# First stage projecting raw rows with the deviation applied from PSUM, and another order in attention's first three steps

**Profile.** The page is one execution under the profiler, slowest core; times in us unless marked ns, Lnnn a source line. Parts: engine busy times, 40 slices in busy tenths (PEclk is TensorE's granted clock), DMA queues, the critical chain, the costliest instruction groups (busy, mean ns, idle before and its releaser), DMA issues.

```text
span 370.4 us, 8928 instructions
## 1 busy us (share of the span) xinstructions
PE 268.8 (73%) x3025; PEld 226.4 (61%) x3041; DVE 257.6 (70%) x688; ACT 189.6 (51%) x395; POOL 217.2 (59%) x199
## 2 busy tenths in 40 slices
PE   0557697657989899898640112599999998999891
PEld 0334465446767677676420000599999897999891
DVE  4997557947889989898748777654757748674530
ACT  0476435116686877867524000346847556584650
POOL 6996349334354554634007950334989898988753
PEclk9988699968999999999955555559999999999996
DMA  8990000630001010110117230104272756726222
GB/s 241 363 385 30 1 1 2 218 124 2 30 30 57 28 57 28 51 36 32 58 57 227 58 113 0 30 28 143 30 257 35 252 108 192 256 40 200 28 30 28
DMA packets 24922, 35.98 MB, mean 97 GB/s; under 512 B 2113, under 2 KB 19521, under 8 KB 24769
## 3 DMA queue, kind: packets, MB, share of 16 engines
q1 hardware_dynamic: 21824, 31.45, 24.9%
q0 software_dynamic: 3072, 4.20, 6.6%
HBM read 29.35 MB, written 6.29 MB: 96 GB/s over the span
## 4 chain that ended last, share of the span: by engine, by line
PE 55%; DVE 21%; issue 12%; POOL 5%; DMA 2%; ACT 1%; DVEq 1%; SPq 0%; ACTq 0%; POOLq 0%
PE bank L1553 10%; PE bank L1393 10%; PE bank L1545 7%; PE bank L1427 5%; PE bank L1404 5%; PE bank L1418 5%; DVE CTX L1141 4%; PE bank L1319 4%; PE bank L1500 3%; DVE CTX L1267 2%; POOL W2l L594 2%; POOL out L624 2%; DMA X<-in_x 2%; PE bank L1327 1%; PE bank L1310 1%
## 5 line engine op out<-in xcount | busy, mean ns | idle before, releaser
L550 POOL TENSOR_TENSOR X<-X,cf 128x512 f32<-128x512 f32 x16 | 16.6, 1039 | 55.9 <-DVE X L1024 45.5
L594 POOL TENSOR_TENSOR W2l<-V,W2h 128x1024 fp32r<-128x1024 f32 x16 | 42.1, 2632 | 1.0 <-ACT W2h L787 1.0
L732 ACT ACTIVATE Ebd<-X 32x512 f32<-32x512 f32 x64 | 40.0, 624 | 3.9 <-DVE X L1049 3.3
L624 POOL DMA_INDIRECT out<-CTX,IDX x16 | 32.8, 2051 | 13.3 <-DVE CTX L1267 11.2
L1545 PE MATMUL bank<-XETf,CTX 128*128 128x256 f32 x128 | 39.9, 394 | 0.0
L1545 PE MATMUL bank<-rounded,W1h 128*128 128x256 f32 x128 | 38.8, 385 | 0.0
L1553 PE MATMUL bank<-W2h,rounded 128*128 128x256 f32 x128 | 37.1, 290 | 1.8 <-POOL W2l L594 1.0
L1553 PE MATMUL bank<-W2l,rounded 128*128 128x256 f32 x128 | 36.0, 282 | 0.0
L1553 PE MATMUL bank<-W2h,HMl 128*128 128x256 f32 x128 | 36.0, 281 | 0.0
L1393 PE MATMUL bank<-rounded,XTh 128*128 128x512 f32 (+1 forms) x128 | 31.0, 366 | 4.4 <-ACT XTh L705 2.8
L1253 DVE TENSOR_TENSOR HMl<-bank,rounded 128x512 fp32r<-128x512 f32 x32 | 22.0, 690 | 17.1 <-ACT rounded L798 16.4
(11 more groups left out here) (209 smaller groups left out, 794.9 us busy)
## 6 DMA issues: line engine op xcount, KB each, us to landing
CTX<-in_w SPq DMA_DIRECT2D x16, 512.0 KB, 6.7
V<-in_w SPq DMA_DIRECT2D x8, 1024.0 KB, 5.6
CTX<-in_ctx SPq DMA_DIRECT2D x4, 1024.0 KB, 12.5
X<-in_x SPq DMA_DIRECT2D x4, 512.0 KB, 7.2
out<-RES SPq DMA_DIRECT2D x16, 128.0 KB, 1.7
x<-RES SPq DMA_DIRECT2D x16, 128.0 KB, 1.8
CTX<-in_b SPq DMA_DIRECT2D x1, 1024.0 KB, 8.8
V<-in_w_qkv SPq DMA_DIRECT2D x1, 768.0 KB, 13.3
```

The source lines that it names most:

```text
L594: nc.gpsimd.tensor_tensor(W2l[:, f, :], W2[:, j, f, :], W2h[:, f, :].bitcast(F32), ALU.subtract).then_inc(w2l_ready, 1)
L624: nc.gpsimd.indirect_dma_start(out[:, :], bass.IndirectOffsetOnAxis(ap=IDX[:, e, h:h + 1], axis=0), Y[:, j, h, :], None, compute_op=ALU.ad ...
L732: last = nc.scalar.activation(Ebd[own, :, b, :], ST[own, :, :], ACT.Copy)
```

**Timings so far.**

| what | us |
|---|---|
| median of 3 runs | 372.67 (372.28 to 375.13) |
| the profiled execution, time | 372.3 |
| the profiled execution, span | 370.4 |
| PE busy | 268.8 (73%) |
| DVE (VectorE) busy | 257.6 (70%) |
| ACT (ScalarE) busy | 189.6 (51%) |
| POOL (GpSimd) busy | 217.2 (59%) |

**Computes.**

```python
def reference(x, ctx, lens, ...):          # x (64,32,256), ctx (64,257,512)
    # cross attention: projection of the rows plus a depooled context
    h = rmsnorm(layernorm(x), g_res) @ W_in.T + b_in
    c = rmsnorm(ctx, g_init)[..., :256]    # scanned over patches, gathered by lens
    x = x + depool(c, lens) + h
    # self attention, 16 heads of 16
    xn = rmsnorm(layernorm(x), norm_w)
    q, k, v = (xn @ W.T + b for W, b in ((Wq, bq), (Wk, bk), (Wv, bv)))
    x = x + xn + softmax(causal(q @ k.T * scale)) @ v @ Wo.T + bo
    # 8 experts, each takes the 256 tokens with the highest gate
    x = x + experts(layernorm(x))
    return x
```

**Modification.** The first stage transposes and projects the raw rows. The mean is taken out of the columns of `w_in` once (a matmul with a constant matrix, `input_means`, and one subtraction), and the reciprocal deviation is applied when VectorE reads the product out of PSUM and adds the row (`projected`). `b_in`, split into three bfloat16 parts, is added by a small matmul into the bank of each context tile; GpSimd no longer adds it. Context tiles have banks of their own (4 and 5 for the first eight). Tiles go in the order 0 to 15, and the first rows, `cf`, `cols` and `w_in` are loaded earlier. The reciprocal roots for context tiles 8 to 15, and their gains and scalings, are placed after the norms of the first eight tiles. In attention's first three steps (`filling`) the next tile is turned ahead of the exponentials on ScalarE, and its low part is taken in the step before on VectorE.

```diff
+        b_in_parts = sb("b_in_parts", [P, D], BF16)
+        b_in_left = sb("b_in_left", [P, D])
...
+        early_banks = [bank[b] for b in (4, 5)]
+
+        def ctx_at(m):
+            return (m + H8) % NT
...
+        def filling(n):
+
+            return isinstance(n, int) and n < 3
...
-            for q in (2, 3):
+            rows_of(0)
+            sp.dma_start(cf[:, :], a["cf"]).then_inc(s_const, 16)
+            sp.dma_start(cols[:, :], a["cols"]).then_inc(s_cols, 16)
+            sp.dma_start(w_in[:, :, :], a["w_in"].rearrange("(c p) e -> p c e", p=P)).then_inc(s_win, 16)
+            for q in range(1, 4):
                 rows_of(q)
-            sp.dma_start(cf[:, :], a["cf"]).then_inc(s_const, 16)
-            sp.dma_start(w_in[:, :, :], a["w_in"].rearrange("(c p) e -> p c e", p=P)).then_inc(s_win, 16)
-            sp.dma_start(cols[:, :], a["cols"]).then_inc(s_param, 16)
-            sp.dma_start(rows[:, first_rows], a["rows"][first_rows].partition_broadcast(P)).then_inc(s_param, 16)
-            for q in range(2):
-                rows_of(q)
+            sp.dma_start(rows[:, first_rows], a["rows"][first_rows].partition_broadcast(P)).then_inc(s_rows_in, 16)
...
-            pool.wait_ge(s_param, 32)
-            for q in (2, 3, 0, 1):
-                pool.wait_ge(s_x[q], 16)
-                with pool.Fori(q * QT, (q + 1) * QT) as n:
-                    nc.gpsimd.tensor_tensor(RES[:, n, 0:D], X[:, n, :], row("b_in"), ALU.add).then_inc(xb_ready, 1)
...
-            pool.wait_ge(power_ready, H8)
-            with pool.Fori(0, H8) as n:
-                gain(n)
-
+            def b_in_rows():
+
+                b = row("b_in")
...
+            def gains(tiles):
+                for m in tiles:
+                    if m % QT == 0:
+                        pool.wait_ge(power_ready, m + QT)
+                    gain(m)
+
+            def all_blocks(tiles):
+                for m in tiles:
+                    if m >= LATE:
+                        pool.wait_ge(b_done, m - LATE + 1)
+                    blocks(m, m % LATE)
+
+            pool.wait_ge(s_rows_in, 16)
+            b_in_rows()
+            pool.wait_ge(s_ctx[0], 16)
+            gains(range(0, H8))
             pool.wait_ge(s_wr, 16)
...
-            pool.wait_ge(power_ready, NT)
             pool.wait_ge(g_ready, 1)
-            for j in range(2):
-                blocks(j, j)
-                gain(H8 + j)
-            with pool.Fori(1, H8 // 2) as i:
-                for j in range(2):
-                    pool.wait_ge(h_done, 2 * i + (j + H8 - 1))
-                    blocks(2 * i + j, j)
-                    gain(2 * i + (H8 + j))
-
+            all_blocks(range(0, H8))
             for c in range(DC):
                 pool.wait_ge(wh_ready, c + 1)
                 nc.gpsimd.tensor_tensor(wl_qkv[:, c, 0:3 * D], w_qkv[:, c, :], wh_qkv[:, c, 0:3 * D].bitcast(F32), ALU.subtract).then_inc(wl_ready, 1)
-
-            for m in range(H8, NT):
-                if m >= H8 + 2:
-                    pool.wait_ge(h_done, m + H8 - LATE + 1)
-                blocks(m, (m + 2) % LATE)
-            pool.wait_ge(xh_ready, NT)
+            gains(range(H8, NT))
+            all_blocks(range(H8, NT))
+            pool.wait_ge(a_taken, NT)
...
+            def rows_turned(n):
+
+                if n >= 2:
+                    act.wait_ge(a_done, n - 1)
                 act.wait_ge(xt_done, n + 1)
-                nc.scalar.activation(HT[:, j, :, :], bank[j][:, 0:D].rearrange("p (c q) -> p c q", c=DC), ACT.Copy).then_inc(ht_ready, 1)
+                nc.scalar.activation(HT[:, n % 2, :, :], bank[n % 2][:, 0:D].rearrange("p (c q) -> p c q", c=DC), ACT.Copy).then_inc(ht_ready, 1)
 
             def scaled(m):
 
+                if m % H8 == 0:
+                    act.wait_ge(rsqrt_ctx, m // H8 + 1)
                 act.wait_ge(cg_ready, m + 1)
-                nc.scalar.activation(CTX[:, m, 0:D], CTX[:, m, 0:D], ACT.Copy, scale=rr[:, bass.ds(m, 1)]).then_inc(u_ready, 1)
-
-            act.wait_ge(s_param, 32)
+                nc.scalar.activation(CTX[:, m, 0:D], CTX[:, m, 0:D], ACT.Copy, scale=rr[:, ctx_at(m):ctx_at(m) + 1]).then_inc(u_ready, 1)
+
+            act.wait_ge(ones_ready, 1)
+            nc.scalar.activation(square[:, 0:1], ones_f[:, 0:1], ACT.Copy)
+            act.wait_ge(s_cols, 16)
             act.wait_ge(s_win, 16)
             for c in range(DC):
                 nc.scalar.activation(w_in[:, c, :], w_in[:, c, :], ACT.Copy, scale=col("g_res", c)).then_inc(win_ready, 1)
-            for n in range(H8):
-                rows_turned(n, n % 2, n < 2)
-                for k in range(NT * max(n - 1, 0) // (H8 - 1), NT * n // (H8 - 1)):
-                    power_of(k)
-
-            act.wait_ge(s_watt, 32)
-            for c in range(DC):
-                nc.scalar.activation(w_qkv[:, c, :], w_qkv[:, c, :], ACT.Copy, scale=col("norm_w", c)).then_inc(watt_ready, 1)
-            act.wait_ge(g_done, 1)
-            nc.scalar.activation(G[:, :], bank[6][:, :], ACT.Copy).then_inc(g_ready, 1)
+            for n in range(NT):
+                rows_turned(n)
+                if n == H8 + 1:
+                    act.wait_ge(g_done, 1)
+                    nc.scalar.activation(G[:, :], bank[6][:, :], ACT.Copy).then_inc(g_ready, 1)
+                if H8 - 4 <= n < H8:
+                    for k in range(2):
+                        power_of(2 * (n - H8 + 4) + k)
+                if n >= H8:
+                    power_of(n)
+                if n in (H8 + 2, H8 + 3):
+                    c = n - H8 - 2
+                    act.wait_ge(s_watt, 32)
+                    nc.scalar.activation(w_qkv[:, c, :], w_qkv[:, c, :], ACT.Copy, scale=col("norm_w", c)).then_inc(watt_ready, 1)
+                if n >= H8 + 2:
+                    scaled(n - H8 - 2)
+            scaled(H8 - 2)
+            scaled(H8 - 1)
             for c in range(DC):
                 act.wait_ge(watt_ready, c + 1)
                 nc.scalar.activation(wh_qkv[:, c, 0:3 * D], w_qkv[:, c, :], ACT.Copy).then_inc(wh_ready, 1)
-            for n in range(H8, H8 + 2):
-                rows_turned(n, n % 2, False)
-            act.wait_ge(rsqrt_ctx, 1)
-            with act.Fori(0, H8 // 2 - 1) as i:
-                for j in range(2):
-                    scaled(2 * i + j)
-                    rows_turned(2 * i + (H8 + 2 + j), j, False)
-            with act.Fori(H8 - 2, NT) as m:
-                scaled(m)
...
+            for m in range(H8, H8 + LATE):
+                scaled(m)
             turned(0)
             normed(1)
+            for m in range(H8 + LATE, NT):
+                scaled(m)
             act.wait_ge(wl_ready, DC)
             act.wait_ge(zeroed, 2)
 
...
                     values(n)
                 if live(n - 2):
                     weights(n - 2)
-                if live(n - 1):
+                if live(n - 1) and not filling(n):
                     exps(n - 1)
                 if live(n + 1):
...
+                if live(n - 1) and filling(n):
+                    exps(n - 1)
...
+            def projected(n):
+                dve.wait_ge(a_done, n + 1)
+                nc.vector.scalar_tensor_tensor(RES[:, n, 0:D], bank[2 + n % 2][:, 0:D], rr[:, NT + n:NT + n + 1], X[:, n, :],
+                                               ALU.mult, ALU.add).then_inc(a_taken, 1)
+
+            def depooled(m, bank_of_m):
+                dve.wait_ge(b_done, m + 1)
+                if m == 0:
+                    dve.wait_ge(a_taken, H8)
+                nc.vector.tensor_tensor(RES[:, m, 0:D], RES[:, m, 0:D], bank_of_m[:, 0:D], ALU.add).then_inc(b_taken, 1)
+
+            def moments_of(m):
+                dve.wait_ge(b_taken, m + 1)
+                nc.vector.bn_stats(stat[:, m, :], RES[:, m, 0:D]).then_inc(stat1_ready, 1)
...
+            for n in range(H8):
+                moments_of_x(n)
+            dve.wait_ge(mean_done, 1)
+            nc.vector.tensor_tensor(w_in[:, :, :], w_in[:, :, :], bank[3][:, 0:D].unsqueeze(1).broadcast_to([P, DC, D]),
+                                    ALU.subtract).then_inc(w_in_centred, 1)
+            dve.wait_ge(stat_ready, H8)
+            moments(EPS_X, first)
+            rsqrt(slice(NT, NT + H8))
             dve.wait_ge(s_const, 16)
-            for j in range(2):
-                xhat(j, H8 + j, j, True)
             dve.wait_ge(hits_ready, 1)
             then(nc.vector.tensor_scalar(hits[:, :, :], hits[:, :, :], 0.0, None, ALU.is_equal))
-            between = {0: lambda: halve(HALF // 2), 1: lambda: halve(HALF // 4), 2: lambda: halve(HALF // 8), 3: any_patch, 4: plugged, 6: picked}
+            between = {0: lambda: halve(HALF // 2), 1: lambda: halve(HALF // 4), 2: lambda: halve(HALF // 8), 3: any_patch, 4: plugged, 5: picked}
             for n in range(H8):
-                if n + 2 < H8:
-                    xhat(n + 2, H8 + n + 2, n % 2, False)
-                dve.wait_ge(xb_ready, n + 1)
-                taken_in(n, H8 + n, bank[2 + n % 2])
```

(129 more changed lines are left out.)

**After the run.** Change in run time: +1.6%.

The changed kernel took 377.8 us (median of 4, 376.3 to 380.4) against 372.5 us before (371.4 to 375.1): ratio 1.0155, 95% interval 1.0113 to 1.0198. It is slower by some 5 us; the forecast was 368.5 us, with 362 to 375 as its range. The profiled execution took 380.4 us, 2.6 us above its median, and that of before 372.3 us, so marks of the two traces differ by more than the medians do.

The account below looks back on a forecast made before the run. No engine is full; the start is bound by chains of waits between VectorE, TensorE and ScalarE. Sum: 372.7 - 1.5 + 4 - 6.5 = 368.7, stated as 368.5 us, with 8 in 10 between 362 and 375 us.

Parts of the forecast that it names:

- First stage: Projection of the context tiles: last projection work, ended at 58.6 us before, comes 1.5 us sooner, less the small bias matmuls.
- the first half of the stage before ran at half pace: First stage before the change: a projection took 1.72 us early and 0.87 us later, so its first half ran at half pace.
- Handover: First stage to attention: late roots (2.4 us) and scalings (0.44 us each) now follow the norms; 4 us put back.
- GpSimd's lateness: Strongest way to end slower: GpSimd's late gains, then blocks, start attention 7 us later; filling wins only 3; 377 us.
- Filling: Attention's first steps: low part of tile 1 and high part of tile 2 come sooner; net win 6 to 7 us.
- until the shares of tile 0 hold the next step: Limit in the filling: tile 2's high part can come some 5 us sooner, until tile 0's shares hold the next step.

**Why the prediction was wrong.**

The forecast was 368.5 us; the kernel took 377.8 us (ratio 1.0155 to before, 1.0113 to 1.0198), outside the range of 362 to 375 us.

**The main cause.** The change put the context work of tiles 8 to 15 between the norms of tiles 0 to 7 and attention's first product. Before, the roots, gains and scalings and half of the matmuls were over when attention's first normed tile came (63.3 us). With the old order of this handover put back, and everything else of the change kept, the kernel took 369.0 us (ratio to before 0.9915, 0.9882 to 0.9948), 8.8 us less. Half of that came back with the roots, gains and scalings ahead of the norms (373.4 us, ratio 1.0039), the other half with the matmuls and additions of four context tiles moved ahead as well: TensorE then does them before the output's router columns instead of behind them. In the traces the stretch from attention's first normed tile to its first product read out was 6.4 us before, 21.0 us with the change, 13.4 us with the first half put back, 7.6 us with both. The traces overstate it: that of the changed kernel is of an execution 2.6 us above its median, that of the whole old handover of one 6.3 us below.

**First stage: 1.5 us won.** About right in the traces: the first normed tile came at 61.19 us instead of 63.34 us, 2.15 us sooner, and a projection took 1.71 us at half clock and 0.86 us at full clock, as before. The eighth tile was read out at 37.6 us; the forecast had some 36.5 us for both kernels, and the kernel before had 37.2 us. That the first half of the stage before ran at half pace was read too broadly: between 20 and 31 us three of its projections took 1.0 to 1.1 us and one 1.9 us. Neither reading carries the 1.5 us. But no gain of the stage showed in the time: with the old handover and the new filling the new stage took 369.0 us, and the old stage with the same filling took 369.0 us too (ratios 0.9915 and 0.9925, with intervals of some 0.0035 to either side, so a gain of 1.5 us isn't ruled out). One cost is in sight: the kernel before worked out the late roots in one call with the others, where an operation on 24 columns took 0.19 us; as a call of their own, with 0.17 us for 8 columns, they add 2.2 us to VectorE, ahead of the norms or behind them.

**Handover: 4 us lost.** This is the step that failed; it cost 14.6 us in the traces, and putting it right gave back 8.8 us by the medians. The sum had the roots (2.4 us; they took 2.2 us) and the first four scalings (0.44 us each; four took 1.70 us), as durations of VectorE and ScalarE, and both came true. What it had wrong were the waits between the engines: it left out three things.

- The matmuls of tiles 8 to 11 used to fill TensorE's time during the norms. They moved behind the router columns, behind two waits of TensorE of 4.2 and 4.5 us. The diff shows this order, and the forecast gave it no price; with the roots and scalings ahead of the norms, the kernels with and without it differ by 4.4 us (373.4 and 369.0 us).
- TensorE's clock fell at these waits. The granted clock was 0.57 from 60 to 70 us, where before it was 1.00, and most of the context tiles then followed each other at 1.07 us, where they do at 0.54 us at full clock. Each group of four took 4.0 us where it takes 2.3 us at full clock, some 3.4 us more for the two groups, by an estimate from these durations. This is part of the loss above. With the matmuls back in the norms the clock stayed at 1.00 and the idle time was 2.0 us, in the one execution that was traced. What the clock costs by itself was not tested.
- The waits go round in a chain of four engines. The first four scalings end at 69.5 us; then TensorE's matmuls free the slots for GpSimd's blocks (the last at 72.8 us), GpSimd clears a buffer and starts its residual, ScalarE's second normed tile waits for that residual (74.06 us), and the last four scalings stand behind it in ScalarE's program (74.57 us). The first product can start when they have been multiplied and added, at 79.5 us. This chain is read from the trace of the changed kernel; a sum of durations of one engine shows none of its waits. The forecast named GpSimd's lateness as the strongest way to end slower, with attention 7 us later and 377 us in all. That the time came out there (377.8 us) is luck: attention's first product was 12.4 us later in the traces, GpSimd had its first blocks done at 64.8 us, 2.9 us before the roots, and came late only further down the chain. The link that was moved alone was another: with VectorE's roots ahead of the router columns the kernel took 375.0 us (ratio 1.0075, 1.0043 to 1.0108).

**Filling: 6 to 7 us won.** The mechanism was right and the size was off by half. On the old kernel alone the new order took 369.0 us against 372.0 us (ratio 0.9925, 0.9891 to 0.9960), 3.0 us; taken out of the changed kernel it cost 2.6 us by the medians (intervals of the two overlap). The first three products do come close together, at 82.16, 85.99 and 92.09 us, but the fourth comes 10.8 us after the third. TensorE, timeline of the changed kernel:

```profile
96.90 1.93 PE L1464 MATMUL bank<-Ebd,X 128*32 128x128 f32 x32 [3.59 <-ACT Ebd L762]
98.76 2.08 PE L1439 MATMUL bank<-rounded,XTh 128*128 128x512 f32 x4
100.64 1.05 PE L1439 MATMUL bank<-rounded,XTl 128*128 128x512 f32 x2
101.49 1.08 PE L1439 MATMUL bank<-rounded,XTh 128*128 128x272 f32 x4
```

The fourth product (L1439) stands in TensorE's program behind the first use of the weights (L1464), which waits 3.59 us for tile 0's exponentials, shares and four copies by ScalarE. The earlier products had been pulled ahead of that wait, so the wait is now idle time, and what follows it runs at half clock: 2.08 us for four matmuls that took 1.17 us at 88.03 us. With the whole old handover the wait is the same, but in that trace the clock stayed up, and the fourth product came 8.3 us after the third. The forecast had this limit in words (until the shares of tile 0 hold the next step) and took no time for it.

**What to carry to other kernels.**

Work that is moved off an early stage lands somewhere: before moving it, list for each engine what stands at the new place, and which engine's idle time it used to fill at the old one. Where several engines hand tiles round, follow one tile through all its links in program order; a sum of busy times of one engine can understate the delay several times over (4 us forecast, 14.6 us between the two traces). When a change bundles two ideas, run each alone: here the small one (the new order of attention's first steps, 369.0 us by itself) was all of the gain that showed, and the large one (the new first stage) lost 9 us by its ending alone.

**What the runs showed of the hardware.**

A copy of 16 columns on VectorE took 3.25 us, against 0.34 us before. It fell into a row of GpSimd work without a gap. Timelines of GpSimd and of VectorE, changed kernel, then the copy in the chain of waits of the kernel before:

```profile
57.65 5.53 POOL L504 TENSOR_TENSOR CTX<-CTX,rows 128x256 f32<-128x256 f32 x8
63.10 1.71 POOL L508 TENSOR_TENSOR GT<-G,cf 128x128 f32<-128x128 f32 x4
```

```profile
61.40 0.16 DVE L1094 TENSOR_TENSOR w_r<-w_r,bank 128x16 f32<-128x16 f32 x1
61.59 3.25 DVE L1097 COPY router_cols<-w_r 128x16 f32<-128x16 f32 x1
```

```profile
63.75 0.34 DVE router_cols L1067
```

It ended at 64.84 us, when GpSimd's row had ended at 64.81 us; the subtraction just before it, with an operand in PSUM, took 0.16 us in the middle of that row. With the late roots ahead of it the copy took 1.01 us and again ended with GpSimd's row; with GpSimd idle around it (the late work put ahead of the norms) it took 0.17 us. The Trainium skill's page "SBUF — State Buffer", section "SBUF: two separate sides", says that a VectorE instruction in a two-port mode, which a float32 copy within SBUF triggers, and one of GpSimd contend for a shared pair of ports under an exclusive lock: whoever starts first has it for the whole instruction, and the other blocks. The traces agree that the copy was held up while GpSimd worked, and go further: here it was held over several GpSimd instructions in a row, 0.4 to 0.7 us each. That it was these ports which held it, no run here shows by itself. It isn't so in every execution: with the old filling and the same first stage the copy took 0.23 us and the two small operations behind it 1.45 us together. In that trace the scalings started 5.0 us after the first normed tile and attention's first product was read out 19.9 us after it, against 6.6 and 21.0 us in the changed kernel, with the same program order up to there. So the stall cost some 1 to 1.5 us at this place; what it costs in the kernel's time was not isolated.

TensorE's clock fell to its lower level behind idle stretches of 3.6 to 4.5 us inside an otherwise busy kernel, three times in the changed kernel between 57 and 97 us, and twice the work right behind the wait, at half speed, was on the chain of waits. A wait of one length doesn't always do it. Before the first weights TensorE waited 3.59 or 3.60 us for ScalarE in the traces of five kernels, all with the new order of attention's first steps; the 32 matmuls behind it took 1.93 or 1.94 us in three of them, 1.66 us in one, and 1.08 us, full clock, with the whole old handover:

```profile
81.97 1.08 PE L1466 MATMUL bank<-Ebd,X 128*32 128x128 f32 x32 [3.59 <-ACT Ebd L765]
```

Executions of one kernel differed by up to 10 us (362.7 to 372.5 us with the whole old handover), and there the time went with the clock: the five executions with a mean granted clock of 0.875 or more took 362.7 to 368.4 us, the six with 0.861 to 0.867 took 369.0 to 372.5 us. That the clock makes this spread is likely, not shown: in the kernel before, an execution at 0.881 took 372.6 us and one at 0.862 took 371.4 us.
